# The triangular inverse of a delta-rule kernel: 16x16 diagonal blocks inverted one per partition by way of DRAM, the last doubling and the way back placed in the later half of a step

## The chip, the cores and the metric

One Trainium2 chip, one core. The metric is device time of one execution in microseconds (us), smaller being better: the median of three runs of the kernel before is 2829.51 us, from 2829.08 to 2829.86.

## What is computed

Two transformer layers on 4 x 512 tokens of width 256, in fp32. Layer 0 adds gated delta-rule attention (32 value heads, 16 key heads, head width 128) and a mixture of 64 experts to its input; layer 1 is a small attention over the four sequences and eight experts. The change concerns the delta rule alone:

```python
def step(Sm, inp):
    q_, k_, v_, g_, b_ = inp
    Sm = Sm * jnp.exp(g_)[..., None, None]
    kv = jnp.einsum('bhk,bhkv->bhv', k_, Sm)
    delta = (v_ - kv) * b_[..., None]
    Sm = Sm + jnp.einsum('bhk,bhv->bhkv', k_, delta)
    o = jnp.einsum('bhk,bhkv->bhv', q_, Sm)
    return (Sm, o)
_, o = jax.lax.scan(step, S0, (qt, kt, vt, gt, bt))
```

The kernel does it in chunks of 128 tokens. Within a chunk it needs the inverse of a unit triangular 128 x 128 matrix for each head and sequence.

## The kernel before, in words

Three parts follow each other: layer norm, gates and routing; the main loop; the combination of the experts with layer 1. The main loop runs over 64 steps g, key head g // 4 and chunk g % 4 (chunk 0 has no state to read, chunk 3 none to write), for two value heads and four sequences at a time. It is a software pipeline written out by hand: in step g each engine works on step g's projections and products, on step g-1's inverse, and on step g-2's solve, state and output. The order of the calls in each engine's `step(g)` is the order of its instructions; engines meet only at semaphores, and an instruction that waits holds up all that stands behind it on its engine. The PSUM banks psF are passed from user to user in the order of a table of places, so a projection waits until ScalarE or VectorE has emptied the bank. Steps 0 to 7 also scatter token rows to the experts' buffers by indirect DMA from GpSimd (`scatter`), and from step 9 an expert unit's matmuls (EX_IN, EX_GATE, EX_UP, EX_DOWN) are spread over the places. A drained end after step 63 runs nine more expert units beside the last two steps' remains.

The calls that the prediction names, by engine, with lines of the profile:
- TensorE: `project` (L743) and `project_z` (L758) make the projections; `turn_...` are transposes (L767, L915); `products` (L789) makes the chunk's matrices; `level_x` (L803) and `level_y` (L813) are the two halves of one doubling of the inverse; `level5_x` (L824) and `level6_x` double on to 64 and 128; `project_out` (L925) applies the output weights; the expert gate is L942.
- VectorE: `conv` (L1387), `key_scales` (L1411 to L1413), `decays` (L1422, a scan), `decayed_products` (L1431), `first_level` (L1441 to L1443), `level` (L1449 and L1450: take in a doubling, transpose it), `residual` (L1466), `row_scales` (L1505, L1508 and the lines 52 to 58 of `newton_rsqrt`), `new_state` (L1492, L1495), `gather_out` (L1520).
- ScalarE: `evacuate` (L1101, L1104) empties a projection, `compact` (L1143, four copies) takes the 32 x 32 diagonal blocks out of ATP into ATc, `inverse_copy` (L1158), `squares` (L1129) sums squares of keys and queries, `out_squares` (L1208) those of the output.
- GpSimd: `scaled_decays` (L1643), `mask` (L1650), `rho_w` (L1661), `gated` (L1678), `normed` (L1684).
- SP issues the loads: `decays_in`, `unit_in`, `head_in`.

The inverse of the 32 x 32 diagonal blocks starts from pairs of rows and doubles four times: `first_level` masks the 1-wide parts, and `level_x`, ScalarE's `inverse_copy`, `level_y` and VectorE's `level` go round once for l = 1, 2, 3, 4 (from 2 to 4, 8, 16 and 32). The round for l = 1 begins in the step of the block itself, those for 2, 3 and 4 stand in the first two thirds of the next step.

## Time and profile before

| | |
|---|---|
| median of three runs | 2829.51 us |
| the profiled execution | 2831.77 us, of it 2830.0 us in the span of the trace |
| TensorE | 2586.3 us busy, 91% of the span |
| VectorE | 2407.9 us, 85% |
| ScalarE | 1828.2 us, 65% |
| GpSimd | 1221.6 us, 43% |
| DMA | 54 GB/s on average |

The busy times are shares of the whole span; the main loop fills most of it, from about 105 to about 2420 us, and its steps are nearly alike. Between 1400 and 1800 us TensorE is busy for 388.36 us and VectorE for 353.73, at a granted TensorE clock of 1.00 (2.4 GHz). A timeline lists an engine's instructions by start and duration; the bracket at a row's end is the time that the engine stood idle before it, with what ended the wait.

### The profile page before, as it was taken

The page shows a single profiled execution, that of the slowest core. Times are in us where ns is not written, and L with a number is a line of the kernel's source. Part 1 is how long each engine was busy: PE and PEld are TensorE (multiplying, and loading weights), DVE is VectorE, ACT ScalarE, POOL GpSimd, SP SyncE. Part 2 cuts the span into 40 slices and gives each one's busy share as a digit, 9 for nine tenths or more (in the row PEclk, how much of TensorE's full clock was granted, in tenths as well). Part 3 has the DMA queues.
Part 4 walks back from the last instruction along what each step waited for, and adds up shares of the span by engine and source line. Part 5 has one row for each costly group of instructions (what it writes and reads, how often), then busy time and mean ns, then how long its engine had stood idle before and what let it go on. Part 6 is the DMA issues. An engine that isn't in the chain of part 4 may idle for free. (4 is left out here: it accounts for less than half of the span.)

```text
span 2830.0 us, 122933 instructions
## 1 busy us (share of the span) xinstructions
PE 2586.3 (91%) x52272; PEld 2191.2 (77%) x52272; DVE 2407.9 (85%) x5070; ACT 1828.2 (65%) x5813; POOL 1221.6 (43%) x1048
## 2 busy tenths in 40 slices
...
GB/s 198 89 80 53 39 42 37 44 35 38 36 40 37 43 37 44 37 44 38 34 47 33 48 34 44 37 44 37 44 37 45 37 33 30 63 203 96 103 62 45
DMA packets 92835, 153.27 MB, mean 54 GB/s; under 512 B 16966, under 2 KB 60661, under 8 KB 91107
## 3 DMA queue, kind: packets, MB, share of 16 engines
...
## 5 line engine op out<-in xcount | busy, mean ns | idle before, releaser
L1387 DVE SCALAR_TENSOR_TENSOR p_y<-p_xr,cw,p_y 128x512 f32<-128x512 f32 x768 | 652.2, 851 | 59.0 <-ACT p_y L1104 40.8
L743 PE MATMUL p_psF<-xnS,w_hl 128*128 128x512 f32 x1536 | 422.6, 411 | 23.8 <-DVE p_ATP L1431 12.3
L1661 POOL TENSOR_TENSOR p_Wr<-p_Ws,p_rho 128x512 f32<-128x512 f32 x96 | 112.0, 1187 | 571.9 <-ACT p_Ws L1202 571.8
L743 PEld LDWEIGHTS p_psF<-xnS,w_hl 128*128 128x128 f32 x1536 | 274.4, 192 | 82.5 <-DVE p_ATP L1431 20.1
L1643 POOL TENSOR_TENSOR p_E<-p_E,p_sj 128x512 f32<-128x512 f32 x128 | 178.5, 1413 | 264.9 <-DVE p_sj L1413 262.2
L925 PE MATMUL p_psO<-p_wout,p_ont 128*128 128x256 f32 x1024 | 248.8, 398 | 1.2 <-ACT p_ont L1215 1.2
L1684 POOL TENSOR_TENSOR p_O<-p_OG,p_sm 128x512 f32<-128x512 f32 x128 | 130.9, 1045 | 235.1 <-DVE p_sm L58 234.8
L1208 ACT ACTIVATE p_O<-p_OG 128x128 f32<-128x128 f32 x512 | 152.1, 298 | 115.5 <-POOL p_OG L1678 113.7
L803 PEld LDWEIGHTS p_psI<-p_Dc,p_M 32*32 32x32 f32 x16384 | 173.3, 105 | 66.0 <-issue 57.7
L1101 ACT ACTIVATE p_xr<-p_psF 128x512 f32<-128x512 f32 x256 | 154.6, 604 | 103.4 <-PE p_psF L743 100.9
L925 PEld LDWEIGHTS p_psO<-p_wout,p_ont 128*128 128x128 f32 x1024 | 196.6, 197 | 30.4 <-ACT p_ont L1215 1.7
L758 PE MATMUL p_psF<-w_hl,xnS 128*128 128x256 f32 x1536 | 210.8, 287 | 5.1 <-ACT p_y L1104 3.0
L803 PE MATMUL p_psI<-p_Dc,p_M 32*32 32x32 f32 x16384 | 202.8, 195 | 11.3 <-DVE p_DTc L1450 6.7
L813 PEld LDWEIGHTS p_psI<-p_Xs,p_DTc 32*32 32x32 f32 x16384 | 167.4, 105 | 57.8 <-issue 52.3
L758 PEld LDWEIGHTS p_psF<-w_hl,xnS 128*128 128x128 f32 x1536 | 195.9, 190 | 15.6 <-ACT p_y L1104 8.0
L813 PE MATMUL p_psI<-p_Xs,p_DTc 32*32 32x32 f32 x16384 | 198.2, 194 | 9.8 <-issue 5.4
L1158 ACT ACTIVATE p_Xs<-p_psI 128x256 f32<-128x256 f32 x320 | 125.0, 391 | 88.9 <-PE p_psI L803 87.2
L1104 ACT ACTIVATE p_y<-p_psF,cw 128x512 f32<-128x512 f32 x256 | 177.8, 694 | 1.6
L1650 POOL TENSOR_TENSOR p_M<-p_ATc,masks 128x512 f32<-128x512 f32 x128 | 175.0, 1367 | 5.3 <-ACT p_ATc L1143 5.2
L1422 DVE TENSOR_TENSOR_SCAN p_E<-p_ab,p_identr 128x512 f32<-128x512 f32 x128 | 171.2, 1338 | 6.7 <-DMA p_ab<-decays 6.7
L1678 POOL TENSOR_TENSOR p_OG<-p_O,p_zs 128x512 f32<-128x512 f32 x128 | 161.1, 1273 | 29.2 <-DVE p_O L1476 27.9
L1431 DVE TENSOR_TENSOR p_ATP<-p_psF,p_E 128x512 f32<-128x512 f32 x256 | 158.8, 680 | 15.1 <-PE p_psF L789 9.2
...
## 6 DMA issues: line engine op xcount, KB each, us to landing
...
```

Of the source, the lines that this page charges most:

```text
L743: m = pe.matmul(b4(psF[f % 2][:, :]), w_hl[:, wp, kt, ty * P:(ty + 1) * P], xnS[:, xp, kt, :].rearrange("p (b t) -> p b t", b=B)[:, :, c * ...
L758: m = pe.matmul(psF[f % 2][:, (b % 2) * 2 * P:(b % 2 + 1) * 2 * P], xnS[:, xp, kt, b * S + c * P:b * S + (c + 1) * P], w_hl[:, wp, kt, 4 * ...
L803: m = pe.matmul(psI[p][quad(q), n * BLK:(n + 1) * BLK], M[quad(q), l - 1, v, b, :], Dc[p][quad(q), v, b, :], start=True, stop=True)
L813: m = pe.matmul(psI[p][quad(q), 256 + n * BLK:256 + (n + 1) * BLK], DTc[p][quad(q), v, b, :], Xs[p][quad(q), v, b, :], start=True, stop=True)
L925: m = pe.matmul(psOO[:, b * D:(b + 1) * D], ont[:, v, b, :], wout[:, v, :], start=(v == 0), stop=(v == 1))
L1104: act.activation(y[:, ty, :, :], b4(psF[f % 2][:, :]), ACT.Copy, scale=cw[:, ty, TAPS - 1:TAPS]).then_inc(s["drained"], 1)
L1387: m = dve.scalar_tensor_tensor(y[:, ty, :, :], xr[:, ty, :, tap:tap + P], cw[:, ty, tap:tap + 1], y[:, ty, :, :], ALU.mult, ALU.add)
L1422: dve.tensor_tensor_scan(flat(E[:, v, :, :]), flat(ab[:, v, :, :]), flat(identr[:, :, :]), 0.0, ALU.mult, ALU.add).then_inc(s["scan"], 1)
L1431: dve.tensor_tensor(ATP[g % 2][:, v, two, :, :], psF[f % 2][:, :].rearrange("p (b u t) -> p b u t", b=2, u=2), E[:, v, two, :].unsqueeze(2 ...
L1643: pool.tensor_tensor(E[:, v, :, :], E[:, v, :, :], over(sj[:, :, v]), ALU.mult).then_inc(s["diag"], 1)
L1650: pool.tensor_tensor(M[:, two, :, :, :].rearrange("p l v b t -> p l (v b) t"), heads(ATc[:, :, :, :]).unsqueeze(1).to_broadcast([P, 2, 2 * ...
L1678: pool.tensor_tensor(OG[:, v, :, :], O1[:, v, :, :], zs[g % 2][:, v, :, :], ALU.mult).then_inc(s["og"], 1)
```

## The change

Three of the four doublings of the 32 x 32 blocks (l = 1, 2, 3) and the first level are taken off TensorE, ScalarE and VectorE. In their place the 64 blocks of 16 x 16 on the diagonals of a step (two heads, four sequences, eight blocks of 16 in each 128) are inverted elementwise, one block in each of 64 partitions:
- SP (`cores_out`): behind compact, ATc is stored to a DRAM buffer, and its 16 x 16 blocks are loaded to U by two DMAs, each of 32 partitions x 16 rows x 16 floats.
- VectorE (`pivots`), in the next step: both 8 x 8 halves of all blocks are inverted by elimination, a memset and twelve small linked operations.
- GpSimd (`join`): the two halves are joined to 16 x 16 by eight operations; in exchange `mask` makes one mask in place of four.
- SP (`cores_back`): two DMAs write the blocks to a second DRAM buffer, one loads them as DTc.
- VectorE (`turn_cores`) transposes DTc; the one doubling left (16 to 32, l = 4) follows on TensorE, moved from the middle of the step to behind project_z.

The copies of compact now change the sign, and compact itself moves on ScalarE. SP issues the loads of step g+1 in step g, behind `cores_back(g-1)` and ahead of `cores_out(g)`.

```diff
+CORE, HALF_CORE = 16, 8
+CORES = 2 * B * (P // CORE)
+ROUND = CORE * CORE + CORE
...
+        U = sb("U", [CORES, ROUND])
+        pivot = sb("pivot", [CORES, 2, HALF_CORE, HALF_CORE])
+        terms = sb("terms", [CORES, HALF_CORE, HALF_CORE, HALF_CORE])
+        halfway = sb("halfway", [CORES, HALF_CORE, HALF_CORE])
...
+            def cores_out(g):
+
+                wait(sp, "compact", g, 4)
+                sp.dma_start(block_rows(blocks_out), ATc[:, :, :, :].rearrange("p v b t -> p (v b t)")).then_inc(apart, 16)
+                sp.wait_ge(apart, 16 * (g + 1))
+                for s_ in range(2):
+                    at = slice(s_ * CORES // 2, (s_ + 1) * CORES // 2)
+                    sp.dma_start(U[at, 0:CORE * CORE], core_rows(blocks_out, s_)).then_inc(gathered, 16)
+
+            def cores_back(g):
+
+                if g < 0:
+                    return
+                if g == 0:
+                    sp.wait_ge(returned, 16)
+                wait(sp, "joined", g, 1)
+                for s_ in range(2):
+                    at = slice(s_ * CORES // 2, (s_ + 1) * CORES // 2)
+                    sp.dma_start(core_rows(blocks_back, s_), U[at, 0:CORE * CORE]).then_inc(returned, 16)
+                sp.wait_ge(returned, 16 + 32 * (g + 1))
+                wait(sp, "spread", g - 2, 4)
+                sp.dma_start(DTc[g % 2][:, :, :, :].rearrange("p v b t -> p (v b t)"), block_rows(blocks_back)).then_inc(inverted, 16)
+
+            def loads(g):
+                if g < STEPS:
+                    decays_in(g)
+                    unit_in(g)
+
             def step(g):
-                decays_in(g)
-                unit_in(g)
-                head_in(g)
+                cores_back(g - 1)
+                loads(g + 1)
+                cores_out(g)
+                if g + 1 < STEPS:
+                    head_in(g + 1)
...
+                wait(pe, "masked", g, 1)
+                wait(pe, "tt", g - 2, 1)
                 pe.nop(nofuse=True)
                 for n in range(2 * B):
                     v, b = n // B, n % B
                     for q in range(4):
-                        m = pe.matmul(psI[p][quad(q), n * BLK:(n + 1) * BLK], M[quad(q), l - 1, v, b, :], Dc[p][quad(q), v, b, :], start=True, stop=True)
+                        m = pe.matmul(psI[p][quad(q), n * BLK:(n + 1) * BLK], M[quad(q), v, b, :], Dc[p][quad(q), v, b, :], start=True, stop=True)
...
-            def first_level(g):
+            def pivots(g):
+
+                dve.wait_ge(gathered, 32 * (g + 1))
+                mark(dve.memset(diagonal, 1.0))
+                for k in range(1, HALF_CORE - 1):
+                    n = HALF_CORE - 1 - k
+                    column = halves_of[:, :, 0:k, k:k + 1].to_broadcast([CORES, 2, k, n])
+                    row = halves_of[:, :, k:k + 1, k + 1:].to_broadcast([CORES, 2, k, n])
+                    rest, product = halves_of[:, :, 0:k, k + 1:], pivot[:, :, 0:k, 0:n]
+                    link(dve.tensor_tensor(product, column, row, ALU.mult))
+                    m = dve.tensor_tensor(rest, rest, product, ALU.add)
+                    if k < HALF_CORE - 2:
+                        link(m)
+                m.then_inc(s["pivoted"], 1)
...
+            def turn_cores(g):
 
                 p = g % 2
                 wait(dve, "halved", g - 2, 2)
-                wait(dve, "spread", g - 2, 4)
                 wait_event(dve, "inverse_mm", "x5", g - 2)
-                wait(dve, "compact", g, 4)
-                link(dve.tensor_tensor(heads(Dc[p][:, :, :, :]), heads(ATc[:, :, :, :]), masks[:, 0, :].unsqueeze(1).to_broadcast([P, 2 * B, BLK]), ALU.mult))
-                link(dve.tensor_tensor(heads(DTc[p][:, :, :, :]), identc[:, :].unsqueeze(1).to_broadcast([P, 2 * B, BLK]), heads(Dc[p][:, :, :, :]), ALU.subtract))
+                dve.wait_ge(inverted, 16 * (g + 1))
                 dve.transpose(heads(Dc[p][:, :, :, :]), heads(DTc[p][:, :, :, :])).then_inc(s["inverse_d"], 1)
...
+            def join(g):
+
+                n = [CORES, HALF_CORE, HALF_CORE, HALF_CORE]
+                lo, hi = slice(0, HALF_CORE), slice(HALF_CORE, CORE)
+                wait(pool, "pivoted", g, 1)
+                for half, left, right in ((0, square[:, lo, lo], square[:, lo, hi]), (1, halfway[:, :, :], square[:, hi, hi])):
+                    link(pool.tensor_tensor(terms[:, :, :, :], left.rearrange("p i k -> p k i").unsqueeze(3).to_broadcast(n), right.unsqueeze(2).to_broadcast(n), ALU.mult))
+                    for k in (4, 2):
+                        link(pool.tensor_tensor(terms[:, 0:k, :, :], terms[:, 0:k, :, :], terms[:, k:2 * k, :, :], ALU.add))
+                    if half == 0:
+                        link(pool.tensor_tensor(halfway[:, :, :], terms[:, 0, :, :], terms[:, 1, :, :], ALU.add))
+                    else:
+                        pool.tensor_tensor(square[:, lo, hi], terms[:, 0, :, :], terms[:, 1, :, :], ALU.add).then_inc(s["joined"], 1)
```

On ScalarE, in the later half of a step, from out_squares (p_O,p_so<-p_OG) on; p_ATc<-p_ATP is compact, p_y,p_ss<-p_psF are the squares of the queries, p_xr and p_y are evacuate(g, 3), p_Xs is inverse_copy. Before:

```order
L1228 ACTIVATE p_xeT<-p_psF 128x256
L1208 ACTIVATE p_O,p_so<-p_OG 128x128 x8
L1129 ACTIVATE p_y,p_ss<-p_psF 128x128 x4
L1158 ACTIVATE p_Xs<-p_psI 128x256
L1101 ACTIVATE p_xr<-p_psF 128x4x128
L1104 ACTIVATE p_y<-p_psF,cw 128x512
L1231 ACTIVATE p_gsb<-p_psF 88x128
L1143 ACTIVATE p_ATc<-p_ATP 32x256 x4
L1120 ACTIVATE p_zs<-p_psF 128x2x256
```

and with the change:

```order
L1268 ACTIVATE p_xeT<-p_psF 128x256
L1248 ACTIVATE p_O,p_so<-p_OG 128x128 x8
L1183 ACTIVATE p_ATc<-p_ATP 32x256 x4
L1168 ACTIVATE p_y,p_ss<-p_psF 128x128 x4
L1140 ACTIVATE p_xr<-p_psF 128x4x128
L1143 ACTIVATE p_y<-p_psF,cw 128x512
L1271 ACTIVATE p_gsb<-p_psF 88x128
L1159 ACTIVATE p_zs<-p_psF 128x2x256
```

compact has moved from behind the expert gate's copy (p_gsb) to ahead of the squares; one inverse_copy has moved behind silu of the gate (p_zs).

On TensorE, from the expert gate's neighbours (p_xeT,p_wgu) on; p_psI<-p_Dc,p_M is level_x, p_psI<-p_Xs,p_DTc level_y, p_psF<-w_hl,xnS project_z, p_psF<-xnS,w_hl project(g, 2), p_psO<-p_wout,p_ont project_out. Before (in a step without keys_state):

```order
L743 MATMUL p_psF<-xnS,w_hl 128x512 x6
L942 MATMUL p_psF<-p_xeT,p_wgu 88x128 x2
L813 MATMUL p_psI<-p_Xs,p_DTc 32x32 x32
L758 MATMUL p_psF<-w_hl,xnS 128x256 x12
L743 MATMUL p_psF<-xnS,w_hl 128x512 x6
L758 MATMUL p_psF<-w_hl,xnS 128x256 x12
L915 MATMUL p_psO<-ident,p_O 128x128 x8
L942 MATMUL p_psF<-p_xeT,p_wgu 88x128 x2
L824 MATMUL p_psI<-p_Dc,p_ATP 32x32 x16
L803 MATMUL p_psI<-p_Dc,p_M 32x32 x32
L925 MATMUL p_psO<-p_wout,p_ont 128x256 x8
L945 MATMUL p_psF<-p_wd,p_hb 128x256
```

and with the change (in a step with the second half of state_update at its head):

```order
L961 MATMUL p_psS<-p_Wr,p_ktok 128x128 x4
L995 MATMUL p_psF<-p_xeT,p_wgu 88x128 x2
L812 MATMUL p_psF<-w_hl,xnS 128x256 x12
L856 MATMUL p_psI<-p_Dc,p_M 32x32 x32
L797 MATMUL p_psF<-xnS,w_hl 128x512 x6
L812 MATMUL p_psF<-w_hl,xnS 128x256 x12
L866 MATMUL p_psI<-p_Xs,p_DTc 32x32 x32
L968 MATMUL p_psO<-ident,p_O 128x128 x8
L995 MATMUL p_psF<-p_xeT,p_wgu 88x128 x2
L978 MATMUL p_psO<-p_wout,p_ont 128x256 x4
L877 MATMUL p_psI<-p_Dc,p_ATP 32x32 x16
L978 MATMUL p_psO<-p_wout,p_ont 128x256 x4
```

level_x of l = 4 stands between project_z and project(g, 2), level_y behind the second project_z; the level_x and level_y of l = 1 behind level5_x and EX_DOWN are gone, and project_out is split around level5_x.

On GpSimd, from mask (p_M) at the end of one step to gated (p_OG) or scaled_decays (p_E) of the next; p_terms, p_halfway and p_U are join, p_Wr is rho_w. Before:

```order
L1650 TENSOR_TENSOR p_M<-p_ATc,masks 128x512
L1692 TENSOR_TENSOR p_hb<-p_gsb,p_usb 88x128
L1650 TENSOR_TENSOR p_M<-p_ATc,masks 128x512
L1661 TENSOR_TENSOR p_Wr<-p_Ws,p_rho 128x512 x2
L1643 TENSOR_TENSOR p_E<-p_E,p_sj 128x512 x2
L1678 TENSOR_TENSOR p_OG<-p_O,p_zs 128x512 x2
```

and with the change:

```order
L1689 TENSOR_TENSOR p_M<-p_ATc,masks 128x256
L1751 TENSOR_TENSOR p_hb<-p_gsb,p_usb 88x128
L1704 TENSOR_TENSOR p_terms<-p_U 64x512
L1706 TENSOR_TENSOR p_terms<-p_terms 64x256
L1706 TENSOR_TENSOR p_terms<-p_terms 64x128
L1708 TENSOR_TENSOR p_halfway<-p_terms 64x64
L1704 TENSOR_TENSOR p_terms<-p_halfway,p_U 64x512
L1706 TENSOR_TENSOR p_terms<-p_terms 64x256
L1706 TENSOR_TENSOR p_terms<-p_terms 64x128
L1710 TENSOR_TENSOR p_U<-p_terms 64x8x8
L1720 TENSOR_TENSOR p_Wr<-p_Ws,p_rho 128x512 x2
L1683 TENSOR_TENSOR p_E<-p_E,p_sj 128x512 x2
```

The second mask of a step is gone, and the eight operations of join stand ahead of rho_w and scaled_decays.

## Rows read from the trace of the kernel before

**Rows 1.** One step of the main loop on TensorE in time order: start us, us, engine.
```profile
1519.17 1.66 PE L743 MATMUL p_psF<-xnS,w_hl 128*128 128x512 f32 x6
...
1541.11 1.70 PE L758 MATMUL p_psF<-w_hl,xnS 128*128 128x256 f32 x12
1542.64 1.55 PE L743 MATMUL p_psF<-xnS,w_hl 128*128 128x512 f32 x6
...
1547.43 0.60 PE L824 MATMUL p_psI<-p_Dc,p_ATP 32*32 32x32 f32 x27 [0.50 <-DVE p_DTc L1450]
...
1548.61 3.72 PE L925 MATMUL p_psO<-p_wout,p_ont 128*128 128x256 f32 x16
...
1554.48 0.75 PE L813 MATMUL p_psI<-p_Xs,p_DTc 32*32 32x32 f32 x64
...
1555.71 1.66 PE L743 MATMUL p_psF<-xnS,w_hl 128*128 128x512 f32 x6
```

**Rows 2.** The same step and the end of the one before on VectorE.
```profile
1510.67 3.58 DVE L1387 SCALAR_TENSOR_TENSOR p_y<-p_xr,cw,p_y 128x512 f32<-128x512 f32 x3
...
1519.56 1.18 DVE L1520 TENSOR_TENSOR acc<-acc,p_psO 128x1024 f32<-128x1024 f32 x1
1520.66 1.11 DVE L1466 SCALAR_TENSOR_TENSOR p_vs<-p_psS,gates,p_vs 128x128 f32<-128x128 f32 x4
1522.20 2.33 DVE L1387 SCALAR_TENSOR_TENSOR p_y<-p_xr,cw,p_y 128x512 f32<-128x512 f32 x3 [0.42 <-ACT p_y L1104]
...
1526.60 0.42 DVE L1449 TENSOR_TENSOR p_Dc<-p_Dc,p_psI 128x256 f32<-128x256 f32 x1
...
1530.96 0.75 DVE L1413 TENSOR_TENSOR p_sj<-gates,p_n 128x8 f32<-128x8 f32 x1
...
1539.69 0.17 DVE L1508 TENSOR_SCALAR p_xq<-p_ss 128x4 f32<-128x4 f32 x1 [0.49 <-ACT p_y L1129]
...
1543.86 0.73 DVE L1441 TENSOR_TENSOR p_Dc<-p_ATc,masks 128x256 f32<-128x256 f32 x1
...
1546.06 0.45 DVE L1443 STREAM_TRANSPOSE p_Dc<-p_DTc 128x256 f32<-128x256 f32 x1
```

**Rows 3.** GpSimd beside it, idle time and its releaser in brackets.
```profile
1510.81 0.88 POOL L1692 TENSOR_TENSOR p_hb<-p_gsb,p_usb 88x128 f32<-88x128 f32 x1 [1.61 <-ACT p_usb L1234]
1511.66 1.26 POOL L1650 TENSOR_TENSOR p_M<-p_ATc,masks 128x512 f32<-128x512 f32 x1
1529.62 2.07 POOL L1661 TENSOR_TENSOR p_Wr<-p_Ws,p_rho 128x512 f32<-128x512 f32 x2 [16.70 <-ACT p_Ws L1202]
```

**Rows 4.** ScalarE in the later half of that step.
```profile
1538.47 0.25 ACT L1129 ACTIVATE p_y<-p_psF 128x128 f32<-128x128 f32 x1
...
1540.94 1.72 ACT L1143 ACTIVATE p_ATc<-p_ATP 32x256 f32<-32x256 f32 x4
```

**Rows 5.** Group of one line, linked small operations of newton_rsqrt: busy us, mean ns.
```profile
L56 DVE TENSOR_TENSOR p_sm<-p_sm 128x12 f32<-128x12 f32 (+2 forms) x198 | 34.0, 172 | 6.8
```

**Rows 6.** Instructions of line 1411 from 500 to 2300 us: ns min/median/max.
```profile
L1411 DVE TENSOR_SCALAR p_sm<-p_ss x50: 160/1002/1009, 520.2 to 2290.0; 128x4 f32<-128x4 f32 x50
```

**Rows 7.** DMA issues by line: KB each, median us to landing.
```profile
cw_raw<-in_conv_w SPq DMA_DIRECT2D x16, 8.0 KB, 4.6
```

**Rows 8.** GpSimd in a step of the first phase, a scatter.
```profile
195.58 0.97 POOL L1708 DMA_INDIRECT expert_in<-p_wgu,put_u  x1 [0.30 <-issue]
```

**Rows 9.** TensorE in steps with scatters, level5_x and project_out.
```profile
196.93 0.60 PE L824 MATMUL p_psI<-p_Dc,p_ATP 32*32 32x32 f32 x27 [2.17 <-DVE p_DTc L1450]
...
351.14 0.90 PE L824 MATMUL p_psI<-p_Dc,p_ATP 32*32 32x32 f32 x26 [2.12 <-DVE p_DTc L1450]
...
352.87 6.16 PE L925 MATMUL p_psO<-p_wout,p_ont 128*128 128x256 f32 x16
...
392.55 0.91 PE L824 MATMUL p_psI<-p_Dc,p_ATP 32*32 32x32 f32 x26 [2.67 <-DVE p_DTc L1450]
```

**Rows 10.** Busy us by engine of a 2 us stretch; PEclk is third from the end.
```profile
354.00:356.00 2.00, 2.00 (x6) 1.57 (x5) 1.93 (x4) 1.93 (x6) 1.39 (x3) 0.50 0.06 18
```

165 lines of the change are left out of this document (77 added, 88 removed).

## The prediction

> **What bounds the kernel now.** The page's share of busy time puts TensorE first, so the first question is whether TensorE is the limit by its work or by a chain that passes through it. I read one step of the main loop in time order on each engine, from one start of project(g, 0) to the next: 1519.17 to 1555.71 us, 36.5 us [rows 1]. TensorE is full there; the one stall in the shown rows is 0.50 us before level5_x [rows 1]. Fewer matmuls would then mean a shorter step, if nothing else closed the loop. Something does. On VectorE the first convolution starts at 1522.20, 3.0 us after project(g, 0), and it had waited 0.42 us for ScalarE's copy of just that projection [rows 2]. From there the same step's work runs in one line: two convolutions, key_scales (done at 1531.71) [rows 2], scaled_decays and gated on GpSimd, out_squares and squares(g, 1) on ScalarE [rows 4], row_scales on VectorE, whose L1508 waited for the squares until 1539.69 [rows 2], then evacuate(g, 3) on ScalarE, and project_z on TensorE at 1541.11, after which TensorE's own queue runs to the next project(g, 0) [rows 1]. So the step is bounded twice: by TensorE's work, and by a loop of three parts.
> A, project(g, 0) to the end of key_scales: 1531.71 - 1519.17 = 12.5 us.
> B, from there to the end of squares(g, 1): 1539.69 - 1531.71 = 8.0 us.
> C, from there to the next project(g, 0): 1555.71 - 1539.69 = 16.0 us.
> A change that only relieves TensorE leaves A and B alone. I price the change by what it does to A, B and C.
>
> **Removed.** Three doubling levels: six groups of 32 x 32 matmuls on TensorE at 0.75 us busy, about 0.70 from start to start [rows 1], 4.2 us a step; three copies on ScalarE; on VectorE three times add-and-transpose, 0.42 us and 0.45, slightly overlapped, 0.8 together, and first_level's mask and subtraction from L1441 at 1543.86 to L1443 at 1546.06, 2.2 us [rows 2]. Only one of these lies on the loop: level(g-1, 2), 0.8 us of A. level(g-1, 3) stood in B, but there VectorE waits for ScalarE anyway, so its removal buys a longer wait.
>
> **Added on VectorE.** pivots: one memset and twelve linked operations of at most 24 elements a partition. The nearest row is the linked 12-element chain of newton_rsqrt, 0.17 us busy [rows 5], 0.2 us from start to start: 2.6 us. It stands before the first convolution, which has to wait for project(g, 0) in any case. Following C below, project_out ends 2.9 us ahead of the next project(g, 0); VectorE then does gather_out (1.18 us), pivots (2.6) and residual (1.11) [rows 2] and is ready at 2.0 us behind project(g, 0), 1 us ahead of the projection's copy. So I take 0; at twice the price per operation it would be 1.6 on the path.
>
> **Added on GpSimd.** join: eight operations of 512 to 64 elements. Rows give 0.88 us for 128 elements and 1.26 for 512 [rows 3]; I take 6 us for the eight, between 4 and 8. GpSimd sat idle 16.70 us before rho_w [rows 3], so its time is hidden, but its company is not. A VectorE operation with both inputs in SBUF stands still while a GpSimd instruction runs: the three operations of a convolution take 2.33 us alone and 3.58 beside 2.1 us of GpSimd work [rows 2, 3], and a 4-element operation goes from 160 to 1002 ns [rows 6]. join begins as soon as pivots is done, which is just before the first convolution. Bounds: 0 if it misses it, 3 x 1.05 us if each of the three sits behind a 512-element instruction; I take the measured pair, 3.58 - 2.33 = 1.25 us. The Trainium skill says so as a rule (SBUF — State Buffer, "Who interferes with whom": a VectorE instruction with two SBUF inputs and a GpSimd instruction that reads SBUF exclude each other for a whole instruction). By that rule the price would be nearer to its upper bound; the trace agrees on the kind of operation. **A: -0.8 + 1.25, about +0.5 (from -0.8 to +2.3).**
>
> **Moved on ScalarE.** compact, four copies, 1.72 us [rows 4], stood behind squares(g, 1) and now stands in front of it, behind out_squares. Before, squares(g, 1) began at 1538.47 with nothing between [rows 4]. Who waits for it: L1508 and row_scales on VectorE, evacuate(g, 3) behind it on ScalarE, the expert gate on TensorE (its PSUM slot) and project_z. Nothing hides it. **B: +1.7.**
>
> **Moved on TensorE and VectorE.** level_x(g-1, 4) now stands between project_z and project(g, 2), and it needs turn_cores, which VectorE does only after row_scales and new_state: where L1441 stood, 4.17 us after L1508, plus a 0.45 us transpose [rows 2], so at 4.65 us into C. project_z starts 1.4 us into C, as now [rows 1], and is through at 2.9, so TensorE waits 1.8 us. From project(g, 2) to the next project(g, 0) took 1555.71 - 1542.64 = 13.1 us; level_x and level_y of level 1 (1.3) and the 0.50 us stall go, level_y(g-1, 4) (0.7) comes in [rows 1]: 12.0. C becomes 4.65 + 0.7 + 12.0 = 17.35, or +1.3; in one step of four new_state is absent, which gives back 0.5 us. **C: +1.1 (0 to +1.6).**
>
> **The DMA round trip.** Each step writes and reads four sets of 512 pieces of 64 bytes. The nearest row is cw_raw, 128 pieces of 64 bytes, 4.6 us to landing [rows 7]. On the way back join ends about 8 us after project(g, 0) and turn_cores comes at 13 + 9.7 + 4.2 = 27, so 19 us are there for two transfers: at 4.6 us each, with 1.2 us of issue, 8 us are spare. Outward, compact ends near 21.5 and pivots comes at 38. I take 0; if time went by pieces (4 x 4.6 = 18.4) turn_cores would be 5 us late. On SP the loads for the next step now stand behind cores_back, which is through near 14 us, when the scan that they wait for is done too: 0.
>
> **The first steps.** For g below 8 GpSimd also issues 16 scatters a step, each 0.97 us and 0.30 to the next [rows 8]. Seven of them stand ahead of rho_w and scaled_decays, and now all stand behind join: 8 + 7 x 1.27 + 2.1 (rho_w) puts scaled_decays at 19 instead of 13. A 19, B 9.7, C 17.35 make 46; before, five such steps took 392.55 - 196.93, 39.1 each [rows 9]. So +7, seven times.
>
> **The sum.** 55 later steps x (0.5 + 1.7 + 1.1) = 182; 7 x 7 = 49; the drained end, where turn_cores waits for a round trip with little beside it, 4 us. The profiled execution is 2831.8 us, so 3067; the median shown is 2.3 lower: **3064 us**.
>
> **Rivals.**
> 1. The clock falls as well. In the first steps TensorE idled 2.1 to 2.7 us before level5_x, and behind the idle of 2.12 us the granted clock was 0.50, the level of 1.2 GHz: project_out took 6.16 us there, 3.72 at full clock [rows 1, 9, 10]. The new order leaves TensorE idle about 2.4 us ahead of the gate (compact's 1.7 and the 0.7 of level_x that left this stretch) and 1.8 ahead of level_x in every step. What is slow ahead of level_x is hidden by its wait; what is slow after it costs 1.0 to 2.4 us a step: 55 to 135 us more, 3120 to 3200. The Trainium skill describes such a pattern (TensorE: Matmul & The Clock Gate, "HAM oscillation"): a kernel that waits once per tile starts each tile cold. The trace bears it out only for the few long idles.
> 2. join misses the convolution and TensorE waits less: A -0.8, B +1.7, C 0 to +1.1, so 0.9 to 2.0 a step: 2900 to 2975.
> 3. Faster. If ScalarE's order did not close the loop, TensorE's work would fall from 36.5 to about 32 us and VectorE would be next: it loses 2.5 + 2.2 us, gains 2.6 + 1.25, and has some 2 us of waits to give, so 34 us a step, 2.5 less: 2830 - 64 x 2.5 = 2670. For it: TensorE has no idle now. Against it: the waits at L1508 and at the first convolution. It decides itself at squares(g, 1): if that ends less than 8.0 us after key_scales, this rival holds.
> 4. The round trip is late by 5 us a step: 3350.
> 5. No change: only if shorter and longer parts cancel, A at -0.8, B at +0.8.
>
> **Numbers.** My case 45% (with its bounds 2980 to 3120), clock 22%, short A and C 12%, faster 12%, round trip 5%, no change 4%. What a measurement tells from no change is about 0.2%. Range: from the lower end of rival 2 to the upper end of rival 1, 2890 to 3210. Faster 0.12, same 0.04, slower 0.84.
>
> **What would show it.** squares(g, 1) ending 9.5 to 10 us after key_scales, with compact between; TensorE idle before the gate on ScalarE and before level_x (line 856) on VectorE's transpose; the first convolution of a step longer than 2.33 us; no DMA named as releaser of pivots or turn_cores; steps of 39 to 40 us. Wrong would be: steps under 36 us with TensorE full, or waits on the DMA of p_U or p_DTc.

## The result, and the profile after

The change made the kernel slower: 3122.4 us (median of four runs, 3122.05 to 3126.88) against 2829.7 for the kernel before beside it, a ratio of 1.104 with a 95% interval of 1.102 to 1.106. The forecast was 3064 us, in a range of 2890 to 3210. The profiled execution has a span of 3125.1 us against 2830.0: 295.1 us to be accounted for.

Three lines of the page of the kernel after: busy us and share of the span by engine, TensorE's granted clock in 40 slices (9 stands for 0.9 and more), and the costliest group (busy us, mean ns, idle time before it):

```profile
PE 2512.7 (80%) x27696; PEld 2053.2 (66%) x27696; DVE 2296.2 (73%) x5390; ACT 1775.9 (57%) x5621; POOL 1520.1 (49%) x1496
...
PEclk7678889999999999999999999999999999988999
...
L1418 DVE SCALAR_TENSOR_TENSOR p_y<-p_xr,cw,p_y 128x512 f32<-128x512 f32 x768 | 674.5, 878 | 76.1 <-ACT p_y L1143 57.9
```

TensorE lost 74 us of busy time and 11 points of its share of the span: it has less to do and waits. The clock row reads 9 in the main loop, which hides a difference: between 700 and 2300 us the mean granted clock is 0.95, and it was 1.00 before. The convolutions take 878 ns each, for 851 before.

The three parts of the prediction's loop, taken in every step of the main loop from the same events (start of project(g, 0), end of key_scales, start of the operation behind squares(g, 1), L1508 before and L1551 now), are the most useful reading. Means in us:

| | A | B | C | step |
|---|---|---|---|---|
| before, steps 12 to 59 | 12.23 | 8.06 | 15.80 | 36.10 |
| after, steps 12 to 59 | 12.02 | 9.96 | 18.13 | 40.10 |
| forecast of the difference | +0.5 | +1.7 | +1.1 | +3.3 |
| measured | -0.2 | +1.9 | +2.3 | +4.0 |

And the span by stretches: from project(0, 0) to project(8, 0) 370.1 us against 304.9, +65.2; from there to project(63, 0), 55 steps, 2208.3 against 1983.0, +225.3; from there to the end 448.0 against 443.9, +4.1. With the 0.4 us ahead of project(0, 0) that is the whole difference.

Step 39 again, the one of [rows 1 to 4], now from 1714.61 to 1755.11 us, and three rows of step 42, whose chunk is c = 2; TensorE by start, duration and, in brackets, the idle time before it with its releaser:

```profile
1714.61 1.65 PE L797 MATMUL p_psF<-xnS,w_hl 128*128 128x512 f32 x6
...
1736.74 0.67 PE L995 MATMUL p_psF<-p_xeT,p_wgu 128*88 128x128 f32 x4 [2.23 <-ACT p_y L1168]
1737.81 2.93 PE L812 MATMUL p_psF<-w_hl,xnS 128*128 128x256 f32 x12 [0.40 <-ACT p_y L1143]
1741.54 0.74 PE L856 MATMUL p_psI<-p_Dc,p_M 32*32 32x32 f32 x64 [0.80 <-DVE p_Dc L1486]
1742.21 1.65 PE L797 MATMUL p_psF<-xnS,w_hl 128*128 128x512 f32 x6
...
1745.90 1.09 PE L968 MATMUL p_psO<-ident,p_O 128*128 128x128 f32 x8
...
1747.79 1.99 PE L978 MATMUL p_psO<-p_wout,p_ont 128*128 128x256 f32 x8 [0.36 <-ACT p_ont L1255]
...
1755.11 1.65 PE L797 MATMUL p_psF<-xnS,w_hl 128*128 128x512 f32 x6
...
1859.82 1.08 PE L856 MATMUL p_psI<-p_Dc,p_M 32*32 32x32 f32 x64 [1.34 <-DVE p_Dc L1486]
1860.82 2.93 PE L797 MATMUL p_psF<-xnS,w_hl 128*128 128x512 f32 x6
```

Before, the expert gate and, later, turn_out (the transpose ahead of project_out) had no wait:

```profile
1539.89 0.60 PE L942 MATMUL p_psF<-p_xeT,p_wgu 128*88 128x128 f32 x4
...
1545.46 1.03 PE L915 MATMUL p_psO<-ident,p_O 128*128 128x128 f32 x8
```

The rows to compare are those with brackets. Ahead of the expert gate (L995) TensorE waits 2.23 us for ScalarE's squares, where it went straight on before. project_z (L812) then takes 2.93 us where [rows 1] show 1.70. Ahead of level_x (L856) it waits 0.80 us for turn_cores (L1486). Later, ahead of project_out (L978), it waits 0.36 us for ScalarE's copy of the turned output, a wait that did not exist before. In step 42 level_x and project(g, 2) are slow as well, 1.08 and 2.93 us for 0.74 and 1.65.

The granted clock beside it, in stretches of 2 us (busy us and instructions of five engines; PEclk is third from the end):

```profile
1738.00:1740.00 2.00, 2.00 (x10) 2.00 (x11) 1.76 (x9) 0.00 (x0) 0.62 (x1) 0.50 0.19 28
1740.00:1742.00 2.00, 1.20 (x58) 0.94 (x60) 2.00 (x4) 0.60 (x1) 1.42 (x2) 0.82 0.20 19
1742.00:1744.00 2.00, 2.00 (x40) 1.71 (x29) 1.93 (x4) 0.49 (x2) 0.97 (x1) 1.00 0.00 0
```

It falls to 0.50, the level of 1.2 GHz, behind the wait ahead of the gate, and is back at 1.00 when project(g, 2) starts. In step 39 the slow stretch ends inside the wait for turn_cores, so it costs nothing there.

ScalarE, with compact (L1183) and the first of the squares behind it:

```profile
1733.68 1.71 ACT L1183 ACTIVATE p_ATc<-p_ATP 32x256 f32<-32x256 f32 x4
1735.42 0.28 ACT L1168 ACTIVATE p_y<-p_psF 128x128 f32<-128x128 f32 x1
```

VectorE, the first convolution, the end of key_scales, the operation behind the squares, and turn_cores:

```profile
1717.64 3.29 DVE L1418 SCALAR_TENSOR_TENSOR p_y<-p_xr,cw,p_y 128x512 f32<-128x512 f32 x3 [1.15 <-ACT p_y L1143]
...
1726.21 0.75 DVE L1444 TENSOR_TENSOR p_sj<-gates,p_n 128x8 f32<-128x8 f32 x1
...
1736.79 0.17 DVE L1551 TENSOR_SCALAR p_xq<-p_ss 128x4 f32<-128x4 f32 x1 [2.35 <-ACT p_y L1168]
...
1740.96 0.43 DVE L1486 STREAM_TRANSPOSE p_Dc<-p_DTc 128x256 f32<-128x256 f32 x1
```

The first convolution takes 3.29 us for 2.33 [rows 2]. GpSimd, whose join makes it so, and below it a step of the first phase:

```profile
276.15 1.16 POOL L1704 TENSOR_TENSOR p_terms<-p_U 64x512 f32<-64x512 f32 x1 [2.39 <-DVE p_U L1475]
...
293.36 2.04 POOL L1720 TENSOR_TENSOR p_Wr<-p_Ws,p_rho 128x512 f32<-128x512 f32 x2
295.36 2.04 POOL L1683 TENSOR_TENSOR p_E<-p_E,p_sj 128x512 f32<-128x512 f32 x2
...
1715.53 1.16 POOL L1704 TENSOR_TENSOR p_terms<-p_U 64x512 f32<-64x512 f32 x1 [7.38 <-DVE p_U L1475]
...
1722.12 0.32 POOL L1710 TENSOR_TENSOR p_U<-p_terms 64x64 f32<-64x64 f32 x1
```

join runs from 1715.53 to 1722.44, 6.9 us, over the whole of that convolution. In the earlier step it starts at 276.15, seven scatters follow, and scaled_decays (L1683) starts at 295.36, 21.8 us after that step's project(g, 0) at 273.60. SP's rows show the way through DRAM: the blocks go out as soon as join is done, DTc is asked for at 1724.71, and turn_cores comes at 1740.96 without a wait.

```profile
1722.46 0.83 SPq L730 DMA_DIRECT2D blocks_back<-p_U  x2
1724.71 0.55 SPq L733 DMA_DIRECT2D p_DTc<-blocks_back  x1
```

### The profile page after: what moved, and what is told of

It is laid out like the page before. It is cut to its first block and busy times, and to the rows that moved or that the text cites. A ratio compares the mean times of both kernels' runs of the same rounds, so it can differ in the third digit from the quotient of the medians.

```text
span 3125.1 us, 74294 instructions
## 1 busy us (share of the span) xinstructions
PE 2512.7 (80%) x27696; PEld 2053.2 (66%) x27696; DVE 2296.2 (73%) x5390; ACT 1775.9 (57%) x5621; POOL 1520.1 (49%) x1496
## 5 line engine op out<-in xcount | busy, mean ns | idle before, releaser
L797 PE MATMUL p_psF<-xnS,w_hl 128*128 128x512 f32 x1536 | 459.7, 438 | 35.4 <-DVE p_ATP L1462 24.2
L812 PE MATMUL p_psF<-w_hl,xnS 128*128 128x256 f32 x1536 | 262.7, 332 | 37.8 <-ACT p_y L1143 37.8
L812 PEld LDWEIGHTS p_psF<-w_hl,xnS 128*128 128x128 f32 x1536 | 247.1, 237 | 60.9 <-ACT p_y L1143 53.5
L978 PE MATMUL p_psO<-p_wout,p_ont 128*128 128x256 f32 x1024 | 256.8, 394 | 26.9 <-ACT p_ont L1255 26.9
L1704 POOL TENSOR_TENSOR p_terms<-p_U 64x512 f32<-64x512 f32 x64 | 74.3, 1160 | 400.9 <-DVE p_U L1475 400.9
L978 PEld LDWEIGHTS p_psO<-p_wout,p_ont 128*128 128x128 f32 x1024 | 185.2, 190 | 64.2 <-ACT p_ont L1255 41.3
L1706 POOL TENSOR_TENSOR p_terms<-p_terms 64x256 f32<-64x256 f32 (+1 forms) x256 | 194.0, 758 | 20.1
L1683 POOL TENSOR_TENSOR p_E<-p_E,p_sj 128x512 f32<-128x512 f32 x128 | 174.2, 1381 | 47.2 <-DVE p_sj L1444 43.6
L821 PE MATMUL p_psF<-ident,p_kq 128*128 128x128 f32 x512 | 89.9, 303 | 93.6 <-ACT p_kq L1153 54.0
L1159 ACT ACTIVATE p_zs<-p_psF 128x512 f32<-128x512 f32 x128 | 76.3, 596 | 153.4 <-PE p_psF L812 153.4
L942 PE MATMUL p_psS<-p_vs,p_TT 128*128 128x128 f32 x1024 | 145.7, 302 | 21.4 <-DVE p_TT L1498 21.3
L995 PE MATMUL p_psF<-p_xeT,p_wgu 128*88 128x128 f32 x440 | 69.9, 281 | 113.5 <-ACT p_y L1168 113.5
L942 PEld LDWEIGHTS p_psS<-p_vs,p_TT 128*128 128x128 f32 x1024 | 138.3, 217 | 30.5 <-issue 30.4
```

The source lines that it names most:

```text
L797: m = pe.matmul(b4(psF[f % 2][:, :]), w_hl[:, wp, kt, ty * P:(ty + 1) * P], xnS[:, xp, kt, :].rearrange("p (b t) -> p b t", b=B)[:, :, c * ...
L812: m = pe.matmul(psF[f % 2][:, (b % 2) * 2 * P:(b % 2 + 1) * 2 * P], xnS[:, xp, kt, b * S + c * P:b * S + (c + 1) * P], w_hl[:, wp, kt, 4 * ...
L942: m = pe.matmul(psS[v][:, b * P:(b + 1) * P], TT[g % 2][:, v, b, :], vs[g % 2][:, v, b, :], start=True, stop=True)
L978: m = pe.matmul(psOO[:, b * D:(b + 1) * D], ont[:, v, b, :], wout[:, v, :], start=(v == 0), stop=(v == 1))
L1683: pool.tensor_tensor(E[:, v, :, :], E[:, v, :, :], over(sj[:, :, v]), ALU.mult).then_inc(s["diag"], 1)
L1706: link(pool.tensor_tensor(terms[:, 0:k, :, :], terms[:, 0:k, :, :], terms[:, k:2 * k, :, :], ALU.add))
```

## The experiments

Kernels 1 to 7 were run once each; for the change and kernels 8 to 11 the time is the median of four runs, which lie within 0.3% of each other (kernel 10: 0.7%). The kernel before took 2825 to 2829 us beside them. Parts A, B and C are means over steps 12 to 59.

| kernel | us | A | B | C | step | first eight steps |
|---|---|---|---|---|---|---|
| before | 2829 | 12.23 | 8.06 | 15.80 | 36.10 | 304.9 |
| the change | 3122 | 12.02 | 9.96 | 18.13 | 40.10 | 370.1 |
| 1 compact back | 3014 | 12.16 | 7.96 | 18.34 | 38.46 | 354.3 |
| 2 turn_cores early | 3016 | 12.17 | 9.82 | 16.41 | 38.41 | 355.2 |
| 3 both | 2859 | 11.87 | 8.08 | 15.88 | 35.84 | 342.8 |
| 4 turn_cores early, filled | 2971 | 11.95 | 9.91 | 15.79 | 37.66 | 352.7 |
| 5 both, scatters later | 2841 | 11.75 | 8.19 | 15.89 | 35.83 | 323.8 |
| 6 both, level_x first | 2833 | 12.41 | 7.99 | 15.01 | 35.42 | 339.3 |
| 7 both, join cut short | 2812 | 10.29 | 8.68 | 16.03 | 35.00 | 343.4 |
| 8 all four | 2815 | 12.44 | 7.97 | 15.01 | 35.42 | 320.9 |
| 9 all four, pivots first | 2797 | 11.65 | 8.43 | 15.04 | 35.12 | 322.6 |
| 10 pivots and join a step sooner | 3351 | 12.92 | 8.46 | 22.67 | 44.04 | 388.0 |
| 11 the same, join last | 2795 | 11.45 | 8.50 | 15.13 | 35.08 | 321.4 |

**1. compact back.** ScalarE's order as it was before the change:

```diff
-                compact(g)
                 squares(g, 1)
                 evacuate(g, 3)
                 expert(g, EX_GATE)
+                compact(g)
```

> One part undone: compact stands behind the expert gate's copy on ScalarE again, as before the change. Theory (the loop through key_scales, out_squares, squares(g, 1) and row_scales sets the step): part B, 9.96 us now, falls by compact's 1.72 to about 8.2, 1.72 x 63 = 108 us; the wait of TensorE ahead of the expert gate, 2.2 us, nearly goes. What the clock then does decides the rest: if the 2.1 us that TensorE would now wait ahead of level_x do not lower it, part C of the steps with c = 2 gives back another 1.6 us (16 x 1.6 = 26): 3122 - 108 - 26 = about 2990. If that wait lowers it, level_x, project(g, 2) and project_z run at 1.2 GHz and C grows by up to 1.6 us in three steps of four: about 3050 to 3090. Rival (ScalarE's order is not on the path, the step is set by VectorE or by the way through DRAM): within 15 us of 3122, with the idle moved elsewhere; if the way through DRAM has no room for a compact that ends 4 us later, waits on the DMA of p_U appear ahead of pivots.

3013.8 us. B is back at 7.96, 2.0 us less, so compact's place is the whole of B's growth. C did not shrink: TensorE's rows in step 39 of this kernel show where the wait went.

```profile
1663.35 0.67 PE L995 MATMUL p_psF<-p_xeT,p_wgu 128*88 128x128 f32 x4 [0.34 <-ACT p_y L1168]
1664.41 1.70 PE L812 MATMUL p_psF<-w_hl,xnS 128*128 128x256 f32 x12 [0.40 <-ACT p_y L1143]
1668.14 0.74 PE L856 MATMUL p_psI<-p_Dc,p_M 32*32 32x32 f32 x64 [2.03 <-DVE p_Dc L1486]
1668.82 2.50 PE L797 MATMUL p_psF<-xnS,w_hl 128*128 128x512 f32 x6
1671.11 2.33 PE L812 MATMUL p_psF<-w_hl,xnS 128*128 128x256 f32 x12
```

The wait ahead of the gate is down to 0.34 us and project_z runs at full speed, but level_x now waits 2.03 us for turn_cores, and now project(g, 2) and project_z behind it take longer, 2.50 and 2.33 us. In steps with C = 18.3, as step 40, the same wait of 2.03 us left the clock alone. Of the 36 steps from 12 to 59 with c = 0, 2 or 3, 17 have a C of 18.3 to 18.6 and 19 one of 19.8 or 19.9. Neither branch of the expectation held for all steps, and the time lies between them.

**2. turn_cores early.** VectorE, into the time in which it waits for ScalarE:

```diff
                 output_weights(g)
+                if g >= 1:
+                    turn_cores(g - 1)
                 row_scales(g)
                 rows_decay(g)
                 if g >= 2:
                     new_state(g - 2, 0)
-                if g >= 1:
-                    turn_cores(g - 1)
                 conv(g, 3)
```

> turn_cores moved ahead of row_scales on VectorE, into time in which VectorE waits for ScalarE; nothing else changes. Theory (level_x waits for turn_cores alone): the 0.80 us of TensorE's wait ahead of level_x in steps with c = 0 and 3, 1.34 in c = 2 and 1.46 in c = 1 go, 1.1 on average over 63 steps: 3122 - 69 = about 3053, if the clock costs nothing more. With the clock counted: the slow stretch that now ends inside the wait would reach into level_x and project(g, 2), as it does now in c = 2, and give back some 1 us in c = 0 and 3: 3053 to 3090. Rival (DTc comes back from DRAM late, so that turn_cores cannot go earlier): VectorE waits on the DMA of p_DTc ahead of row_scales, no gain or a loss.

3015.6 us, 107 less than the change, more than the 69 expected for the waits alone. TensorE's rows of steps 39 and 40:

```profile
1666.37 0.67 PE L995 MATMUL p_psF<-p_xeT,p_wgu 128*88 128x128 f32 x4 [2.23 <-ACT p_y L1168]
1667.43 2.51 PE L812 MATMUL p_psF<-w_hl,xnS 128*128 128x256 f32 x12 [0.39 <-ACT p_y L1143]
1669.88 1.08 PE L856 MATMUL p_psI<-p_Dc,p_M 32*32 32x32 f32 x64
1670.88 1.87 PE L797 MATMUL p_psF<-xnS,w_hl 128*128 128x512 f32 x6
...
1706.10 0.67 PE L995 MATMUL p_psF<-p_xeT,p_wgu 128*88 128x128 f32 x4 [2.17 <-ACT p_y L1168]
1707.16 1.70 PE L812 MATMUL p_psF<-w_hl,xnS 128*128 128x256 f32 x12 [0.39 <-ACT p_y L1143]
1708.79 0.75 PE L856 MATMUL p_psI<-p_Dc,p_M 32*32 32x32 f32 x64
1709.47 1.66 PE L797 MATMUL p_psF<-xnS,w_hl 128*128 128x512 f32 x6
```

level_x follows project_z without a wait. In step 39, behind a wait of 2.23 us ahead of the gate, project_z, level_x and project(g, 2) are slow; in step 40, behind one of 2.17 us, all three are at full speed. In the changed kernel nearly the same wait in step 40 had left project_z slow:

```profile
1777.18 0.67 PE L995 MATMUL p_psF<-p_xeT,p_wgu 128*88 128x128 f32 x4 [2.16 <-ACT p_y L1168]
1778.24 2.92 PE L812 MATMUL p_psF<-w_hl,xnS 128*128 128x256 f32 x12 [0.39 <-ACT p_y L1143]
```

So the gain holds both terms: the waits, and in the steps with c = 0 the clock, which stays up. VectorE waited for DTc once, 5.3 us in the drained end, and never in the main loop: the rival is out.

**3. Both.** The two edits together.

> Both edits: compact back behind the expert gate's copy, turn_cores ahead of row_scales. Theory: B 8.2, and C loses TensorE's wait ahead of level_x and the slow clock with it: project_z runs in 1.6 us and level_x stands right behind it, C = 1.07 + 1.6 + 0.7 + 12.9 = 16.3 in three steps of four, as long as before the change; A stays at 12.0. Step 12.0 + 8.2 + 16.1 = 36.3 against 36.1 before the change, clock 1.00 in all steps. The first eight steps keep most of their 65 us: 2830 + 13 + 55 + 4 = about 2900 (2870 to 2930). Rival (what was taken from TensorE, 4 us a step, makes the step shorter once nothing waits): under 2800. Rival (the clock falls at some other wait): clock under 0.98 between 700 and 2400 us and over 2940.

2859.0 us. The step is 35.84 us, 0.26 less than before the change. TensorE around the gate, step 19:

```profile
858.06 0.67 PE L995 MATMUL p_psF<-p_xeT,p_wgu 128*88 128x128 f32 x4 [0.34 <-ACT p_y L1168]
859.12 1.70 PE L812 MATMUL p_psF<-w_hl,xnS 128*128 128x256 f32 x12 [0.40 <-ACT p_y L1143]
860.75 0.75 PE L856 MATMUL p_psI<-p_Dc,p_M 32*32 32x32 f32 x64
```

One wait of 0.34 us, none ahead of level_x, and each of these groups at full speed. The clock is not at 1.00 in every step, as was expected: in part A of the steps with c = 2, where TensorE waits some 2.0 us for ScalarE's copy of p_kq, its mean is 0.86. So 4.3 us a step between the change and this kernel are the places of two calls. What the change takes off TensorE is real; the busy times of PE between 700 and 2300 us, of the kernel before and of this one:

```profile
700.00:2300.00 1600.00, 1557.36 (x35468) 1371.90 (x35467) 1415.74 (x2823) 1212.90 (x3964) 655.28 (x547) 1.00 0.14 40
...
700.00:2300.00 1600.00, 1456.37 (x18574) 1234.74 (x18570) 1357.38 (x3070) 1179.31 (x3849) 883.49 (x863) 0.99 0.20 50
```

At 36.10 and 35.84 us a step that is 35.1 us of a step and 32.6. The step is shorter by 0.26 us for those 2.5, but the added work stands against it: kernel 7 shows what join costs. The rest of the difference to the kernel before stands in the first steps.

**4. The clock by itself.** Kernel 2 with the six matmuls of project(g, 3) issued twice, the second time over the same bank (told=False leaves out the first signal):

```diff
                 turn_queries(g)
+                project(g, 3, told=False)
                 project(g, 3)
```

> turn_cores ahead of row_scales, compact left where the change put it, and the six matmuls of project(g, 3) issued twice in every step (the second time over the same bank, the output unchanged), 1.55 us more work a step for TensorE, in the place in which it waits 2.2 us for compact and the squares. Theory (the clock falls because of that wait): the granted clock stays at 1.00, project_z takes 1.6 us instead of 2.9, level_x and project(g, 2) run at full speed in c = 2: 1.3 us a step or more less than with the early turn alone, about 80 us, in spite of 1.55 us more work; about 2985. Rival (the clock is not lowered by this wait, or costs nothing): equal to the run with the early turn alone, or slower by up to 1.55 x 63 = 98 us.

2971.1 us, 44 less than kernel 2, with 1.4 us more work for TensorE in every step (3.04 us for 1.66). Its rows in step 38, c = 2:

```profile
1599.14 3.04 PE L797 MATMUL p_psF<-xnS,w_hl 128*128 128x512 f32 x12 [0.47 <-DVE p_ATP L1463]
...
1603.96 0.67 PE L995 MATMUL p_psF<-p_xeT,p_wgu 128*88 128x128 f32 x4 [0.89 <-ACT p_y L1169]
1605.03 1.70 PE L812 MATMUL p_psF<-w_hl,xnS 128*128 128x256 f32 x12 [0.39 <-ACT p_y L1144]
1606.65 0.75 PE L856 MATMUL p_psI<-p_Dc,p_M 32*32 32x32 f32 x64
```

The wait ahead of the gate is 0.89 us, and project_z and level_x run at full speed. C falls from 17.34 to 16.23 in the steps with c = 2 and from 17.61 to 16.25 in those with c = 3; in c = 0 and 1, where kernel 2 had the full clock already, it does not move. The mean granted clock of part C in the steps with c = 2 and 3 is 1.00, and was 0.90 in kernel 2. The clock's cost is shown; my size, 80 us, took it for all steps.

**5. Scatters later.** On kernel 3, GpSimd's order in steps 0 to 7; scatters 7 to 12, which stood one by one between the later calls, go into the loop at the end:

```diff
                     join(g - 1)
-                scatter(g, 0)
...
-                scatter(g, 6)
                 if g >= 2:
                     rho_w(g - 2)
+                scatter(g, 0)
                 scaled_decays(g)
                 if g >= 2:
                     gated(g - 2, 0)
                     gated(g - 2, 1)
+                scatter(g, 1)
                 if g >= 2:
                     state_decay(g - 2)
+                scatter(g, 2)
+                scatter(g, 3)
                 if g >= 2:
                     normed(g - 2)
                 mask(g)
+                for n in range(4, 13):
+                    scatter(g, n)
```

> On top of both edits (2859 us): in steps 0 to 7 six of the seven scatters that stood between join and rho_w on GpSimd move behind gated, state_decay and mask; from step 8 on nothing changes. Theory (in these steps part B is long because scaled_decays stands behind join and seven scatters): steps 2 to 7 lose most of B's excess, 17.4 - 8.2 = 9 us, until GpSimd is full: its own work in such a step with the gaps of the scatters is about 36 to 43 us; so steps of 41 in place of 44.2, 7 x 3 = 21 us, at most 7 x 5 = 35: 2824 to 2838. Rival (GpSimd is full in these steps whatever the order): within 5 us of 2859.

2841.0 us, 18 less; the first eight steps take 323.8 us for 342.8. The order was half of what they had lost. The other half is GpSimd's own work: in the step at 258.95 us the splitting of the weights ends at 265.0 and join starts at 264.96, with no idle between.

**6. level_x first.** On kernel 3, TensorE:

```diff
                     state_update(g - 2, 1)
+                if g >= 1:
+                    level_x(g - 1, 4)
                 expert(g, EX_GATE)
                 project_z(g, (0, 1))
-                if g >= 1:
-                    level_x(g - 1, 4)
                 project(g, 2)
```

> On top of both edits (2859 us): level_x moves on TensorE from behind project_z to ahead of the expert gate, out of part C into part B, where TensorE waits for ScalarE. Theory (C is TensorE's own queue, B is not): C falls by level_x's 0.70 us, B stays at 8.1, since 0.4 us of wait and the 0.3 ahead of project_z take it up only in part: 0.3 to 0.7 x 55 = 16 to 39 us, 2820 to 2843. Rival (TensorE has no room in B either, so that what goes in C comes back in B): 2859 within 6.

2832.6 us, 26 less. C falls by 0.87 us and B stays, as expected; A takes back 0.54, most of it in the steps with c = 0 (11.97 to 13.62). In step 40, with c = 0, two things differ from kernel 3. VectorE comes to the first convolution without a wait, 3.7 us after project(g, 0), where it started after 3.0 us behind a wait of 0.29 us for ScalarE: the step is now bounded there by VectorE's gather_out, pivots and residual. And the first operation of key_scales, on four elements a partition, takes 2.28 us for 1.01:

```profile
1584.19 2.28 DVE L1442 TENSOR_SCALAR p_sm<-p_ss 128x4 f32<-128x4 f32 x1
```

rho_w on GpSimd (2.03 us) started 0.24 us ahead of that operation in kernel 3 and starts 0.22 us behind it here, at 1584.41; the two end within 0.03 us of each other.

**7. join cut short.** On kernel 3, from block 8 on GpSimd does one of join's eight operations:

```diff
                 wait(pool, "pivoted", g, 1)
+                if g >= 8:
+                    pool.tensor_tensor(square[:, lo, hi], terms[:, 0, :, :], terms[:, 1, :, :], ALU.add).then_inc(s["joined"], 1)
+                    return
```

> On top of both edits (2859 us), seven of join's eight operations are left out from the block of step 8 on, which changes the result: the blocks' off-diagonal halves are then wrong. Theory (join stands in the way of the first convolution, 3.3 us beside it against 2.33 alone, and that convolution is on the path): A falls by 0.96 us in every step, 55 x 0.96 = 53 us, 2806. Rival (the convolution has room behind it, key_scales waits for another): A falls by less than 0.3 us and the time stays within 15 us of 2859.

2812.3 us, 47 less, near the expected 53. VectorE's first convolution and the first operation of key_scales (L1442) of step 39:

```profile
1533.28 2.33 DVE L1418 SCALAR_TENSOR_TENSOR p_y<-p_xr,cw,p_y 128x512 f32<-128x512 f32 x3 [1.13 <-ACT p_y L1143]
...
1539.63 0.16 DVE L1442 TENSOR_SCALAR p_sm<-p_ss 128x4 f32<-128x4 f32 x1
```

The convolution is at 2.33 us again, 0.96 less, and L1442 takes 0.16 us for 1.0, since rho_w on GpSimd now starts behind it. B grew by 0.6 at the same time, since rho_w now ends behind key_scales and scaled_decays has to wait for it, so the step is 0.84 us shorter, not 1.6. So 0.84 us a step is the price of join's seven operations in kernel 3. Without them the step is 35.00 us, 1.1 less than before the change.

**8. All four.** Kernels 5 and 6 together, which makes four reorderings with the two of kernel 3.

> The four reorderings together (compact back, turn_cores early, scatters later, level_x ahead of the gate). If the gains of the single edits add up: 2859 - 28 - 28 = about 2803, 0.7% faster than before the change. If GpSimd is full in the first steps and TensorE in the others: 2850 to 2860, 1% slower than before the change.

2814.6 us (2813.3 to 2817.2), a ratio to before of 0.995 with an interval of 0.994 to 0.997: the version with the new inverse is ahead, and the gains of 5 and 6 (18 and 26) nearly add up to 44.

**9. pivots first.** On kernel 8, so that join starts sooner:

```diff
+                if g >= 1:
+                    pivots(g - 1)
                 if g >= 1:
                     history(g - 1, 0)
                 decays(g, 0)
                 if g >= 3:
                     gather_out(g - 3)
-                if g >= 1:
-                    pivots(g - 1)
```

> On top of the four reorderings (2814.6 us): pivots moves on VectorE from behind gather_out to ahead of the first scan of its step, so that join starts some 2.5 to 3.5 us sooner; nothing is left out. Theory (join is paid for by the two-input operations of VectorE that lie under it, the first convolution above all): join then covers the first convolution for 1.4 us in place of its whole length, the convolution takes 2.4 to 2.9 us instead of 3.3 to 3.4, but the scan or gather_out lies under join instead, in time in which VectorE waits for project_out in three steps of four: A falls by 0.4 to 0.9 us, 55 x 0.65 = 36 us, 2780 (2765 to 2800). Rival (what join costs is the work that it adds to GpSimd ahead of rho_w and scaled_decays, not the company of the convolution): within 8 us of 2814.6 in the later steps, since scaled_decays already waits for key_scales.

2797.1 us (2794.8 to 2798.7), ratio 0.989 (0.987 to 0.991). A falls by 0.79 us, B rises by 0.46. The gain is half of what was expected: the first convolution, expected at 2.4 to 2.9 us, takes 3.1 on average over steps 12 to 59, and took 3.2 in kernel 8.

**10. pivots and join in the step before.** On kernel 8, pivots(g) ahead of conv(g, 2) on VectorE and join(g) behind mask(g) on GpSimd; the calls for block g - 1 at the head of the next step go:

```diff
                     level(g - 1, 4)
+                pivots(g)
                 conv(g, 2)
...
                 mask(g)
+                join(g)
```

> On top of the four reorderings (2814.6 us): pivots and join move into the end of the step before, pivots behind level(g-1, 4) and ahead of conv(g, 2) on VectorE, join behind mask on GpSimd. Theory (join costs where it lies beside a two-input operation on the path): conv(g, 2) and the scan of the next step then lie under join, and the first convolution runs in 2.33 us; where VectorE has idle ahead of gather_out (0.6 to 1.4 us in three steps of four) nothing of it reaches the path, so A falls by about 1 us there: 40 x 1 = 40 us, 2775 (2760 to 2800). Against it: U must have landed from DRAM 5 us sooner; if it has not, pivots waits on that DMA ahead of conv(g, 2) and the time is over 2830.

3350.5 us, ratio 1.183: I had missed what stands behind join. One row of the list of waits (engine, tile and line, releaser: us in total, times, longest):

```profile
PE p_psF L998 <- POOL p_hb L1749: 349.8, 55, 8.2
```

The expert's product (p_hb, L1749) is queued on GpSimd behind join, and EX_DOWN on TensorE (L998), ahead of the next project(g, 0), waits for it 55 times for 6.4 us on average. C grew by 7.7 us. That wait is 350 of the 536 us lost against kernel 8; beside it the mean granted clock between 700 and 2300 us is 0.87 for 0.99, and how the other 186 us divide was not taken apart.

**11. The same with join last.**

```diff
-                join(g)
...
                 next_weights(g, 2)
+                join(g)
```

> As the kernel with pivots and join in the step before, but join stands behind the expert's hidden product and behind the splitting of the weights on GpSimd, at the very end of its step. Theory (the 3350 us came from the hidden product alone: it stood behind join, EX_DOWN on TensorE waited for it 6.4 us in 55 steps, and the next project(g, 0) behind EX_DOWN): EX_DOWN's wait is gone, 350 us of the 536 and the slow clock behind it come back, and the time is within 30 us of the 2797 of the version with pivots first. If the first convolution beside join is what that version still pays, it is faster than 2797, by up to 0.5 x 55 = 28 us. Rival (pivots waits on U from DRAM, or join beside conv(g, 2) costs what it saves): slower than 2797, over 2815.

2794.8 us (2792.2 to 2798.2), ratio 0.988 (0.986 to 0.990). The place of that one call is worth 556 us. Whether it is ahead of kernel 9 can't be told: their times overlap.

## Why the prediction was right, and where its sizes were off

**The number.** 3122 us lies 2 us above the bounds of the prediction's own case (2980 to 3120) and at the foot of its clock rival (3120 to 3200); below, what came of each term.

**The loop.** That TensorE's full queue was not the limit by itself, and that the step is A, B and C, held. Kernels 1 and 2 bear it out: nearly all of what each takes out of B or C (2.0 and 1.7 us) comes off the step (1.6 and 1.7). So does kernel 7: with the two calls and most of join out of the way, a step gains 1.1 us of the 2.5 that left TensorE, and with join in it, in kernel 3, 0.26. The rival that forecast 2670 us decided itself at squares(g, 1), as the text said: in the rows of step 39 it ends 9.8 us after key_scales.

**B, +1.7, measured +1.9.** compact takes 1.71 us and stands where it was said to, and kernel 1 takes the 2.0 back.

**A, +0.5, measured -0.2.** join's company costs the first convolution 0.96 us in step 39, for which I took 1.25 from the rows; the level that left was worth 0.8; the remaining 0.4 us, which I did not foresee, lie in step 39 between the two convolutions: the second half of residual and the two copies behind it (L1509, L1498) take 1.80 us from start to start, and took 2.16 (L1466, L1455). pivots takes 2.4 us, for a forecast 2.6, and costs nothing on the path: the convolution waits 1.15 us for ScalarE behind it. The rule of the Trainium skill (SBUF — State Buffer, "Who interferes with whom"), as the prediction read it, would have put the price near its upper bound of about 3 us (an estimate); the trace bears out the kind of operation that suffers, not that size (3.29 us beside join, 2.33 in kernel 7 without most of it).

**C, +1.1, measured +2.3: the step of the prediction that was mis-sized.** Its first half was right to 0.1 us: level_x was to start 4.65 us into C and starts at 1741.54 - 1736.79 = 4.75 in step 39. The second half was not: "12.0" from project(g, 2) to the next project(g, 0) is 1755.11 - 1742.21 = 12.9 there. I subtracted the removed groups and the stall ahead of level5_x, but the removed groups had also covered ScalarE's copy of the turned output: project_out starts 1.89 us behind turn_out (L968), where my terms leave 1.40 (3.15 before, less the stall of 0.50, level_x's 0.65 and level5_x's 0.60), and 0.36 of that is a wait on the copy. Before, the copy was done 1.4 us ahead of project_out, which started 3.15 us behind turn_out at 1545.46. Of the rest of the 0.9 us, level5_x and the two halves of project_out take 0.2 us longer than they did in one piece, and project(g, 2) and the project_z behind it 0.1 each. On top, the clock: in steps with c = 2, C is 1.6 us longer (19.9) than in those with c = 0 and 3 (18.3), since level_x and project(g, 2) run at 1.2 GHz.

**The clock.** It was a rival, at 22%, and not in the sum. It came, and the way that it was described came with it: slow work ahead of level_x is hidden by level_x's wait, slow work behind it is not. In part C of the changed kernel that leaves about 1.6 us in one step of four, 0.4 us a step or 22 us, where the rival had 55 to 135. The clock also falls in part A of the steps with c = 2, to a mean of 0.86; what that costs no run separates. Kernel 4 shows the cause, since more work in the wait makes the kernel faster. The Trainium skill's pattern (TensorE: Matmul & The Clock Gate, "HAM oscillation") describes such a loop, and the trace agrees in part: the clock falls behind a wait that comes back once a step (0.50 behind 2.23 us), but not in every step. The length of that one wait does not decide it: ahead of the gate in step 40, 2.16 us lowered the clock in the changed kernel and 2.17 us did not in kernel 2, and ahead of level_x 2.03 us lowered it in step 39 of kernel 1 and not in step 40.

**The first steps, +49, measured +65.** Of the order of join, scatters and scaled_decays the direction was right; scaled_decays comes at 21.8 us where I said 19, since join is 8.4 us long there for my 6 and the step at 273.60 has rho_w at 293.36 behind the seventh scatter. Part C of that step is longer too, 19.5 us for the 17.35 of the forecast. Kernel 5 gives 19 us of it back.

**The rest.** The way through DRAM costs nothing in the main loop, as taken: a load of U lands after 1.9 us, and turn_cores comes 16 us after DTc is asked for. VectorE waits for DTc once, 2.6 us in the drained end. The drained end is 4.1 us longer, for 4. The sum: 3064 + 55 x 1.2 (C) - 55 x 0.7 (A) + 55 x 0.2 (B) + 16 (first steps) = 3119, against 3122 measured. The sizes of A and C erred in opposite directions, by -38 and +66 us: that the sum came within 2% is in part luck. Rival 2's range does not follow from its terms: 0.9 to 2.0 us in 55 steps, with the 53 us of the first steps and the end, make 2932 to 2992, not 2900 to 2975.
